# Five sequences of attention ahead of the first feed-forward product instead of four, with layer norms on ScalarE and without filler products

## What was changed

Sequences 0 to 4 now run ahead of up(0), with scores one sequence ahead and one buffer of probabilities. `keep_warm` is gone, and `WARM_UP` is 7 instead of 9. The two layer norms go from VectorE to ScalarE (as scale and shift, the shift made by GpSimd), except sequence 0's first. VectorE makes the table of sines and the cosine products of sequence 0. In the first five sequences the inverse sums are spread by 16 products of TensorE with a broadcast operand, where GpSimd widened them before; q and k are transposed into two neighbouring banks and copied at once. The W1 splits all go into up(0). Sequence 5 takes the place that sequence 4 had within up(0), the down units and refills are shared out anew, and transfers are issued in another order.

```diff
-WARM_UP = 9
+WARM_UP = 7
-EARLY_TRANSPOSE, EARLY_SCORES = 5, 7
+EARLY_X2, EARLY_PROJECT = 6, 7
+NEXT_TRANSPOSE, NEXT_SCORES = 5, 7
-UNITS_IN = {4: (0, 5, 5, 1, 1), 5: (1, 3, 0, 1, 0), 6: (1, 3, 0, 1, 0), 7: (1, 3, 0, 1, 0), 8: (1, 3, 0, 1, 0),
-            9: (2, 4, 1, 1, 1), 10: (1, 4, 1, 1, 1), 11: (1, 4, 1, 1, 1), 12: (1, 4, 1, 1, 0),
-            13: (2, 4, 1, 1, 1), 14: (1, 5, 1, 1, 1), 15: (1, 4, 1, 2, 0)}
+UNITS_IN = {5: (2, 4, 1, 2, 0), 6: (1, 4, 1, 2, 0), 7: (1, 4, 1, 2, 0), 8: (1, 4, 1, 1, 0),
+            9: (2, 4, 1, 2, 0), 10: (1, 4, 1, 2, 0), 11: (1, 4, 1, 2, 0), 12: (1, 4, 1, 1, 0),
+            13: (2, 4, 1, 2, 0), 14: (1, 5, 1, 2, 0), 15: (1, 4, 1, 2, 0)}
...
 # GpSimd
+                if c:
+                    pool.wait_ge(rnorm_made, c + 1)
+                    nc.gpsimd.tensor_tensor(x_shift[:, u, :], x_minus_mean[:, u, :], rnorm[:, u, 0:1], ALU.mult)\
+                        .then_inc(shift_made, 1)
...
 # ScalarE
+            def normalise(c):
+                u = c % 2
+                act.wait_ge(shift_made, c)
+                act.wait_ge(roped, c)
+                nc.scalar.activation(qk_normed[:, 0:D].rearrange("p (n g d) -> p g n d", g=GROUPS, d=HD),
+                                     x_tile(c).rearrange("p (g n d) -> p g n d", g=GROUPS, d=HD), ACT.Identity,
+                                     bias=x_shift[:, u, :], scale=rnorm[:, u, 0:1]).then_inc(normed, 1)
+                nc.scalar.activation(qk_normed[:, D:QK], ctx_tile(c), ACT.Copy, scale=rnorm[:, u, 1:2])\
+                    .then_inc(normed, 1)
...
-            for f in range(1, TILES):
+            for f in range(1, TILES + 1):
                 exponentials(f, (0,))
-                copy_inv(f - 1)
-                exponentials(f, (1, 2))
+                if f >= 2:
+                    normalise_x2(f - 2)
+                exponentials(f, (1,))
+                normalise(f + 2)
+                if f < TILES:
+                    copy_qk(f + 1)
+                exponentials(f, (2,))
                 if f >= 2:
                     copy_x2_t(f - 2)
                 exponentials(f, (3,))
-                if f + 2 < TILES:
-                    copy_qk(f + 2)
-                split_w1_hi(f - 1)
+                copy_inv(f)
...
 # VectorE
             def first_period(f):
-                if f + 1 < TILES:
-                    mask_and_max(f + 1, (0, 1))
-                divide(f - 1)
-                turn_probs(f, (0,))
-                if f + 1 < TILES:
-                    mask_and_max(f + 1, (2,))
-                turn_probs(f, (1,))
-                if f + 1 < TILES:
-                    mask_and_max(f + 1, (3,))
-                turn_probs(f, (2,))
-                add_attention(f - 1)
-                turn_probs(f, (3,))
-                invert(f)
-                sum_x2(f - 1)
-                variance_x2(f - 1)
-                normalise_x2(f - 1)
+                mask_and_max(f, (0, 1))
+                if f:
+                    divide(f - 1)
+                mask_and_max(f, (2, 3))
+                turn_probs(f, (0, 1))
+                if f < TILES:
+                    moments(f + 3)
+                turn_probs(f, (2,))
+                if f:
+                    if f == 1:
+                        dve.wait_ge(gates_made, 1)
+                    add_attention(f - 1)
+                    sum_x2(f - 1)
+                invert(f)
+                turn_probs(f, (3,))
+                if f:
+                    variance_x2(f - 1)
...
 # TensorE
             def first_period(f):
                 if f:
-                    project(f - 1)
+                    pe.wait_ge(divided, f)
+                if f < TILES:
+                    transpose_qk(f + 1)
                 if f >= 2:
                     transpose_x2(f - 2)
-                if f + 2 < TILES:
-                    transpose_qk(f + 2)
-                    keep_warm(1)
-                    scores(f + 2)
-                else:
-                    keep_warm(2)
+                if f:
+                    project(f - 1)
+                if f < TILES:
+                    scores(f + 1)
                 transpose_inv_sum(f)
                 apply_values(f)
...
             transpose_qk(0)
             scores(0)
-            transpose_qk(1)
-            scores(1)
             pe.wait_ge(w_out_landed, 16)
-            for f in range(TILES):
+            for f in range(TILES + 1):
                 first_period(f)
-            project(TILES - 1)
-            transpose_x2(TILES - 2)
-            keep_warm(4)
             transpose_x2(TILES - 1)
             up(0)
             unit = 0
-            for f in range(TILES, SEQS):
+            for f in range(TILES + 1, SEQS):
                 unit = period(f, unit)
```

More of the change, by code:

```diff
@@ L124, in build @@
         minus_half = sb("minus_half", [P, 2])
+        x_minus_mean = sb("x_minus_mean", [P, 2, 1])
+        x_shift = sb("x_shift", [P, 2, 1])
+        x2_minus_mean = sb("x2_minus_mean", [P, 2, 1])
+        x2_shift = sb("x2_shift", [P, 2, 1])
         wait_slots = sb("wait_slots", [P, 8])
@@ L178, in build @@
         roped = sem("roped")
[L179 to L182, removed]
+        shift_made = sem("shift_made")
+        qk_transposed = sem("qk_transposed")
+        qk_copied = sem("qk_copied")
         scored = sem("scored")
@@ L225, in value_banks, with project_bank, inv_bank, x2_bank @@
             return ps[:, first:first + BLOCKS, 0:PER_GROUP * BLOCK]
-        def key_bank(f):
-            return FFN if f < TILES else BACK
+        def project_bank(b):
+            return EARLY_PROJECT if b < TILES else BACK
+        def inv_bank(f):
+            return FRONT if f < TILES else BACK
+        def x2_bank(b):
+            bank, first = (EARLY_X2, D // 2) if b < TILES else (FRONT, 0)
+            return ps[:, bank, first:first + D // 2].bitcast(FP16)
         def halves_of(tensor):
@@ L299, in _ @@
             load_keys(2)
+            sp.dma_start(gates[:, 0:1], g_xattn.partition_broadcast(P)).then_inc(gates_landed, 16)
+            sp.dma_start(gates[:, 1:2], g_ffn.partition_broadcast(P)).then_inc(gates_landed, 16)
             load_w0(1)
             load_w0(2)
+            for b in range(TILES, X_RING):
+                load_x(b)
+            load_ctx(TILES)
             for n in range(W1_PARTS // 2):
                 load_w1(n)
+            load_ctx(TILES + 1)
+            load_keys(3)
+            load_ctx(TILES + 2)
             sp.dma_start(bias0[:, :], bias0_in).then_inc(bias_landed, 16)
             sp.dma_start(bias1[:, :], bias1_in.partition_broadcast(P)).then_inc(bias_landed, 16)
-            for b in range(TILES, X_RING):
-                load_x(b)
             for n in range(W1_PARTS // 2, W1_PARTS):
                 load_w1(n)
[L310 to L314, removed]
+            load_keys(4)
+            load_ctx(TILES + 3)
+            load_keys(5)
             load_keys(6)
+            load_keys(7)
             for p in range(RAW_RING, RAW_RING + PAIRS):
                 load_w0(p)
-            load_keys(7)
+            load_keys(8)
+            turn(0)
+            load_keys(9)
             load_w0(PAIRS + RAW_RING)
             load_w0(PAIRS + RAW_RING + 1)
-            turn(0)
-            load_keys(8)
             turn(1)
-            load_keys(9)
             load_keys(10)
@@ L429, in _ @@
             pool.wait_ge(const_made, 4)
[L430 to L442, removed]
-            rope(1)
[L444 to L448, removed]
-            for f in range(1, TILES):
-                widen(f)
-                x2_inverse_root(f - 1)
+            for c in range(3):
+                inverse_roots(c)
+            rope(1)
+            for f in range(TILES):
+                rope(f + 2)
+                if f:
+                    x2_inverse_root(f - 1)
+                inverse_roots(f + 3)
+            rope(TILES + 2)
             x2_inverse_root(TILES - 1)
[L453 to L456, removed]
             unpack_hidden(0, range(HIDDEN_RING))
-            for f in range(TILES, SEQS):
+            for f in range(TILES + 1, SEQS):
                 period(f)
@@ L485, in exponentials, with normalise_x2 @@
                     act.wait_ge(masked, HEADS * f + h + 1)
-                    row = probs_of(f)[:, h * P:(h + 1) * P]
+                    row = probs[:, h * P:(h + 1) * P]
                     nc.scalar.activation(row, row, ACT.Exp, bias=minus_max[:, f % 2, h:h + 1], scale=-1.0,
                                          accum_out=prob_sum[:, f % 2, h:h + 1]).then_inc(exped, 1)
+            def normalise_x2(b):
+                u = b % 2
+                act.wait_ge(x2_shift_made, b + 1)
+                if b >= 2:
+                    act.wait_ge(x2_transposed, b - 1)
+                nc.scalar.activation(x_normed[:, u, :], x_tile(b), ACT.Identity, bias=x2_shift[:, u, :],
+                                     scale=x2_rnorm[:, u:u + 1]).then_inc(x2_normed, 1)
             def copy_x2_t(b):
@@ L516, in split_w0_hi @@
```

(126 more changed lines are left out.)

214 lines of the change are left out of this document (75 added, 139 removed).

## The computation

```python
def _layernorm(x, axis=-1, eps=1e-05):
    m = jnp.mean(x, axis=axis, keepdims=True)
    v = jnp.var(x, axis=axis, keepdims=True)
    return (x - m) / jnp.sqrt(v + eps)
...
def _L0_xattn_ref(q, k, v, q_norm_w, k_norm_w, w_out):   # 16 heads of 32, 4 key heads
    q, k = _rms_norm(q, q_norm_w), _rms_norm(k, k_norm_w)
    ...
    q = q * cos + _rotate_half(q) * sin
    k = k * cos + _rotate_half(k) * sin
    scores = jnp.einsum('bgnqd,bgkd->bgnqk', qg, k) * scale
    scores = jnp.where(causal, scores, -1e+30)
    attn = jax.nn.softmax(scores, axis=-1)
    out = jnp.einsum('bgnqk,bgkd->bgnqd', attn, v)
    return out.transpose(...).reshape(B, T, C) @ w_out.T

def _L0_ffn_ref(x, W0, bias0, W1, bias1):
    X = x.reshape(-1, H).astype(jnp.float16)
    D = jnp.dot(X.astype(jnp.float32), W0.T) + bias0        # 512 -> 2048
    D = jax.nn.gelu(D, approximate=False).astype(jnp.float16)
    E = jnp.dot(D.astype(jnp.float32), W1.T) + bias1        # 2048 -> 512
    return E.astype(jnp.float16)
# x (16, 128, 512), ctx_512 (16, 128, 128)
x = x + tanh(g_xattn) * _L0_xattn_ref(_layernorm(x), ctx_512, ctx_512, ...)
x = x + tanh(g_ffn) * _L0_ffn_ref(_layernorm(x), ...)
```

## Baseline

| what | value |
|---|---|
| time, median of 3 runs | 434.58 us |
| time of the profiled execution | 430.71 us |
| its span in the profile | 428.9 us |
| PE busy (matmul) | 392.3 us, 91% |
| DVE busy (VectorE) | 294.1 us, 69% |
| ACT busy (ScalarE) | 202.1 us, 47% |
| POOL busy (GpSimd) | 160.1 us, 37% |

### Its profile

One profiled execution on the slowest core, in us unless ns is written; L12 is line 12 of the kernel. 1 busy time (PEld: TensorE's weight loads), 2 busy tenths in 40 slices (PEclk: granted clock), 3 DMA queues, 4 the chain that ended last, 5 costly groups with the idle time before them and its releaser, 6 DMA issues.

```text
span 428.9 us, 8868 instructions
## 1 busy us (share of the span) xinstructions
PE 392.3 (91%) x3190; PEld 280.3 (65%) x3190; DVE 294.1 (69%) x1069; ACT 202.1 (47%) x677; POOL 160.1 (37%) x186
## 2 busy tenths in 40 slices
PE   8468866999999889989999999999999999999996
PEld 3244433478776555668877667678866766788884
DVE  5877745688978777979845886799747584562112
ACT  1625666276665547633373663733385361333000
POOL 5472111161946466515213745607024621010330
PEclk9758967999999999999999999999999999999999
DMA  6993000214204120133500132133610000220001
GB/s 194 290 385 131 18 21 6 98 61 150 98 2 139 50 72 2 42 90 110 169 29 18 57 116 71 57 117 99 199 51 2 27 25 26 75 98 2 24 24 49
DMA packets 33467, 35.28 MB, mean 82 GB/s; under 512 B 3216, under 2 KB 26896, under 8 KB 33296
## 3 DMA queue, kind: packets, MB, share of 16 engines
q1 hardware_dynamic: 32704, 34.62, 25.0%
q10 hardware_dynamic: 720, 0.10, 0.1%
HBM read 30.52 MB, written 4.19 MB: 81 GB/s over the span
## 4 chain that ended last, share of the span: by engine, by line
PE 55%; DVE 15%; ACT 11%; POOL 10%; issue 7%; DMA 1%; ACTq 0%; POOLq 0%; DVEq 0%
PE ps L928 22%; PE ps L951 13%; ACT probs_even L487 7%; PE ps L898 7%; PE ps L891 6%; POOL qk_sin L364 4%; DVE probs_t L632 2%; POOL qk_roped L376 2%; POOL qk_roped L372 2%; PE ps L875 2%; PE ps L863 2%; DVE w_lo L691 2%; DVE probs_even L622 1%; DVE w_lo L676 1%; DVE x_normed L670 1%
## 5 line engine op out<-in xcount | busy, mean ns | idle before, releaser
L951 PE MATMUL ps<-w_hi,hidden 128*128 128x512 f32 x256 | 108.2, 423 | 0.4 <-issue 0.4
L928 PE MATMUL ps<-x_t,w_hi 128*128 128x512 f32 x256 | 100.5, 392 | 1.4 <-ACT x_t L493 1.4
L951 PE MATMUL ps<-w_lo,hidden 128*128 128x512 f32 x256 | 100.2, 391 | 0.0
L928 PE MATMUL ps<-x_t,w_lo 128*128 128x512 f32 x256 | 99.7, 390 | 0.0
L487 ACT ACTIVATE probs_even<-probs_even,minus_max 128x128 f32<-128x128 f32 x224 | 86.6, 389 | 18.1 <-DVE minus_max L622 18.1
L401 POOL CAST hidden<-hidden 128x512 fp32r<-128x512 f16 x64 | 44.9, 714 | 91.8 <-ACT hidden L501 56.3
L501 ACT ACTIVATE hidden<-ps,bias 128x512 f16<-128x512 f32 x64 | 44.0, 688 | 70.4 <-PE ps L928 70.4
L898 PE MATMUL ps<-w_out,mixed_t 128*128 128x512 f32 x128 | 62.6, 635 | 3.1 <-DVE mixed_t L643 3.1
L951 PEld LDWEIGHTS ps<-w_hi,hidden 128*128 128x128 f32 x256 | 48.4, 189 | 15.7 <-issue 6.0
L676 DVE TENSOR_TENSOR w_lo<-w_raw,w_hi 128x512 fp32r<-128x512 f32 x64 | 53.2, 833 | 6.1 <-ACT w_hi L516 4.4
L928 PEld LDWEIGHTS ps<-x_t,w_hi 128*128 128x128 f32 x256 | 48.0, 188 | 12.5 <-ACT x_t L493 1.7
(11 more groups left out here) (70 smaller groups left out, 458.2 us busy)
## 6 DMA issues: line engine op xcount, KB each, us to landing
w_raw<-in_w_t SPq DMA_DIRECT2D x40, 512.0 KB, 4.0
x_ring<-in_x SPq DMA_DIRECT2D x16, 256.0 KB, 2.8
out<-x_ring SPq DMA_DIRECT2D x16, 256.0 KB, 2.0
ctx_ring<-in_ctx SPq DMA_DIRECT2D x16, 64.0 KB, 2.5
w_out<-in_w_out_t SPq DMA_DIRECT2D x1, 1024.0 KB, 10.7
keys_ring<-in_ctx SPq DMA_DIRECT2D x16, 64.0 KB, 2.0
keys_ring<-in_ctx SPq DMA_DIRECT2D x16, 48.0 KB, 1.8
keys_ring<-in_ctx SPq DMA_DIRECT2D x16, 32.0 KB, 2.2
```

The costliest lines, as they stand in the source:

```text
L928: last = nc.tensor.matmul(ps[:, FFN + f % 2, :], half[:, f % W0_RING, k, :], x_t[:, k, :], start=(k == 0 and half is w0_hi), stop=(k == KC ...
L951: last = nc.tensor.matmul(ps[:, FFN + t % 2, :], hidden[:, c % HIDDEN_RING, f % CHUNK, :], half[:, f * D:(f + 1) * D], start=(f == 0 and h ...
```

## A guess before measuring

Ahead of the first up product no engine is full and TensorE's serial chain bounds; from about 117 us TensorE is busy 93% or more. Gains of 6, about 4, 2 to 3 and a small up(0) term summed to about 14 us: 420 us, 80% 410 to 431.

## On the chip

Change in run time: -5.0%.

The changed kernel took 411.2 us (median of 4 runs, 410.19 to 412.6), the kernel before 433.67 us beside it: a ratio of 0.9501, 95% interval 0.9427 to 0.9574. The profiled execution took 410.2 us, its span is 408.4 us against 428.9. It is faster by 22 us, and the range of the prediction just holds it. Some executions of a kernel run at a lower granted clock and take over 1.5% longer than its fastest; ratios and times leave them out, unless all executions are named.

The account below looks back on a forecast made before the run.

Parts of the forecast that it names:

- The first up product 6 us earlier: Ahead of up(0): five sequences end near 75 us, so the first up product starts near 78 us instead of 83.90.
- The pace of 12 us a sequence: Ahead of up(0): estimated time per sequence, with ScalarE near 10 us a sequence; value products stood 11 to 14 us apart.
- About 4 us of TensorE's work leave the full part: From about 117 us on, TensorE busy 93% or more: one sequence's transposes, scores and value products leave, about 4 us.
- 2 to 3 us of idle time in the first down phase: First down phase: four periods of eight units replace five thinner ones, where TensorE idled 4.4 of 63 us; 2 to 3 us gained.
- A normalisation and a rope chain less in up(0), 1 to 2 us, half of it given back: The first up product loses both, 1 to 2 us gained; W1 splits moving into it give half back.
- about 14: Whole kernel: the sum of the predicted gains, about 14 us.
- The way to the other side: Front: without identity products TensorE stays at clock 0.50, 14 us a sequence, up product near 90 us, kernel 438 us; slower 0.07.

## Afterwards

### Why the prediction was right on the side and short in size

The main cause of the gain is the fifth sequence ahead of the first up product: with four sequences ahead in the changed kernel's order, and the down units shared out as in the kernel before, 424.6 us were measured instead of 411.2, so 13.4 of the 22 us go with it. It works in two ways. In the front it costs little: the first up product starts at 76.62 us with five sequences and at 76.46 us with four, because the chain from the values of sequence 3 through division, projection, residual and norm to the up product takes 11.5 us (12.9 us in the kernel before), in which most of sequence 4 fits. That the starts are nearly equal is in part the clock of these two traces: counted from the values of sequence 3 it is 14.6 us with five sequences, 3.1 us more. And it takes one of five periods out of the first down phase, which falls from 72.9 us in the kernel before to 62.4 us.

With four sequences ahead the changed kernel is still 7.1 us faster than the kernel before beside it (424.6 us against 431.72). This goes with the front: four sequences in 76.5 us instead of 83.9. The larger part of that is that the first value products no longer stand behind the rope and the scores of sequence 2 (29.0 us instead of 33.7); this is read from the chains of waits, and no run changes that order alone. Later stages differ too and nearly cancel: the first down phase is 4.5 us longer than in the kernel before, the two behind it are 2.8 and 0.9 us shorter.

The forecast of 420 us was 9 us too high, and 411.2 us lies 1.2 us inside the edge of the range. The prediction point by point:

- "The first up product 6 us earlier": 7.3 us. The pace of 12 us a sequence was 10.6 to 11.9 us. The reason it gave, work taken away, holds for part of it only. With two idle products a sequence put back into the changed kernel the first up product came 3.9 us later, with four W1 splits put back 3.8 us, with the norms put back 1.2 us, each read from one trace (by medians these kernels took 3.0, 2.7 and 1.4 us more, with overlapping intervals). But taken out of the kernel before, the idle products made it slower by 0.85%, and with the splits moved as well it was slower by 1.8%. In the old order leaving them out did not pay.
- "About 4 us of TensorE's work leave the full part": from start to start the scores, inverse sums, values and transposes of one sequence take 1.10, 0.59, 1.43 and about 0.5 us in the kernel before, 3.6 us.
- "2 to 3 us of idle time in the first down phase": this is the term that was mis-sized, by 4 to 5 us. The phase fell by 10.6 us, 3.6 of them work, so 7.0 us were waiting and hand-over. The size had been taken from the busy column, which shows 58.58 us of 63 busy in the kernel before. In the timeline the up and down products are recorded with 0.39 us each and start 0.227 us apart, so a gap behind one of them shows less than it costs. The length of a period shows it whole: with 5 units of down work 13.9 to 14.6 us in the kernel before, with 8 units 15.9 us in the changed kernel. Three more units are 2.7 us of TensorE's work and lengthened the period by 1.3 to 2.0 us. The Trainium skill, in "Perfetto Trace Analysis", section "Identifying the Most-Contended Engine", holds matmul busy share a poor measure of how close a kernel is to its limit, because pipelined instructions look smaller in the trace. That busy time misleads, this trace agrees; but here the records are longer than the distance of the starts (0.39 against 0.227 us), so they hide idle time.
- "A normalisation and a rope chain less in up(0), 1 to 2 us, half of it given back": 1.2 us, though all W1 splits are in it.
- Not in the sum: 1.5 us between up(1) and up(3), of which 1.0 us lie in the third down phase (55.3 us instead of 56.3), where the units are shared out anew; no run separates them.
- The terms of the sum give 12.5 to 14 us, so its "about 14" is their upper end; the traces show 20.5 us.
- The way to the other side, TensorE at the low clock without idle products and the up product near 90 us, did not happen: the granted clock in the windows of 10 us from 20 to 80 us was 0.60, 1.00, 0.83, 1.00, 0.66, 1.00. Something like it was seen in the old order: the kernel before without its idle products, and with the W1 splits moved, had 0.50 from 30 to 40 us, the first up product at 86.6 us, and took 440.8 us. In the new order, with idle products put back, the projections took about as long as without them (3.5 to 5.2 us against 3.5 to 5.3). Why the clock holds there without them is not shown.

What stays open: why the kernel with four sequences ahead in the new order takes 77.4 us for its first down phase, at a clock of 0.91, where the kernel before takes 72.9 us at 1.00 with the same shares. The trace shows the waits (7.5 us of idle time instead of 5.9) and the lower clock behind them, and in a long period its chain of waits runs through the norm on ScalarE (0.80 us) and the exponentials behind it (5.2 us), but no run separated these. Open is also in which stages the norms should stand on which engine: on VectorE they shorten each of the first two down phases by 2.4 us and lengthen each of the first three up stages by 1.6 us.

### What to carry to other kernels

Where a stage must wait for a serial chain over several engines before the large product can start, put the next independent piece of work into that chain rather than filler: here the large product started at 76.62 us with a whole further sequence of attention ahead of it and at 76.46 us without. Size what a stage would gain by the length of its periods against TensorE's own work in them, from the starts of its products, and not from the busy column. And test filler products in the order in which they will run: the same kind of product was worth 0.85% in one order and cost about 3 us by medians, with overlapping intervals, in the other.

### What the runs showed of the hardware

Behind short waits of TensorE its products can be slower, and that can cost as much as the waits. With four sequences ahead in the new order the granted clock was 0.92 in a window in which TensorE was busy 7.52 us of 10, and 0.74 in the next, where it was busy all of the time, and value products took 2.10 us there instead of 1.28. Of the two windows the first lost 2.5 us to waits, and the second about 2.6 us to the clock, an estimate from the 0.74. It does not follow from the idle time alone: in the same phase the kernel before idled 5.9 us of 72.9 at a clock of 1.00, this one 7.5 of 77.4 at 0.91.

A norm of 128x512 takes 803 ns on ScalarE, as scale and shift; on VectorE, as subtract and multiply, it takes 514 ns with 32-bit output and 539 ns with 16-bit output. The Trainium skill, in "Trainium Architecture — The Big Picture", section "The five engines, in one table", gives VectorE up to about 3 times the pace of ScalarE per element for simple arithmetic; here the ratio of the whole instructions is 1.5 to 1.6.
